# A graph network on one core: clearing the counts, the first products and the turning of edge data are moved between engines and stages

**Profiler page.** The page is one execution under the profiler, slowest core; times in us unless marked ns, Lnnn a source line. Parts: engine busy times, 40 slices in busy tenths (PEclk is TensorE's granted clock), DMA queues, the critical chain, the costliest instruction groups (busy, mean ns, idle before and its releaser), DMA issues. The chain is left out here.

```text
span 2835.9 us, 50524 instructions
## 1 busy us (share of the span) xinstructions
PE 1909.5 (67%) x12996; PEld 1536.8 (54%) x13092; DVE 1726.2 (61%) x4717; ACT 1476.5 (52%) x6018; POOL 1530.9 (54%) x1612
## 2 busy tenths in 40 slices
PE   3666679983788888788888985555555555555552
PEld 2222259982576767667676775444444444444452
DVE  8999975764465655555655456555555555555534
ACT  2333320011575756665666552666666666666650
POOL 3000000012777777777777732777777777777740
PEclk8999999995898988997988795555555555555555
DMA  2000000013555555555555532222222222222210
GB/s 51 2 0 0 0 1 10 2 37 99 156 149 146 147 145 146 147 146 145 146 146 146 144 77 62 70 70 68 69 69 68 69 69 68 69 70 69 68 35 12
DMA packets 160293, 226.50 MB, mean 80 GB/s; under 512 B 85969, under 2 KB 121787, under 8 KB 160203
## 3 DMA queue, kind: packets, MB, share of 16 engines
q0 software_dynamic: 62720, 180.33, 24.0%
q1 hardware_dynamic: 95715, 44.28, 5.9%
q10 hardware_dynamic: 1768, 0.81, 0.1%
HBM read 215.83 MB, written 9.43 MB: 79 GB/s over the span
## 5 line engine op out<-in xcount | busy, mean ns | idle before, releaser
L2519 POOL DMA_INDIRECT mem<-rows_d,src_i x784 | 743.1, 948 | 256.7 <-issue 237.9
L2519 POOL DMA_INDIRECT mem<-kv_d,src_i x784 | 741.6, 946 | 253.3 <-issue 238.7
L3142 ACT ACTIVATE mem<-mem 128x16 f32<-128x16 f32 x3136 | 632.8, 293 | 3.2
L2771 ACT ACTIVATE mem<-psum,ab 128x512 f32<-128x512 f32 x294 | 201.2, 684 | 383.6 <-PE psum L2717 246.7
L3123 PE MATMUL psum<-ident,mem 8*128 8x8 f32 x784 | 183.2, 358 | 271.6 <-DVE mem L3058 271.6
L3123 PEld LDWEIGHTS psum<-ident,mem 8*128 8x128 f32 x784 | 173.9, 322 | 297.9 <-DVE mem L3058 297.9
L2743 PEld LDWEIGHTS psum<-mem 128*128 128x128 f32 x1568 | 279.5, 211 | 96.3 <-issue 88.1
L3035 DVE TENSOR_TENSOR mem<-psum,mem 128x512 f32<-128x512 f32 x98 | 67.8, 692 | 397.2 <-DMA mem<-kv_d,src_i 397.2
L1142 PE MATMUL psum<-mem 128*125 128x500 bf16 x784 | 209.3, 390 | 145.0 <-DVE mem L1129 122.0
L2717 PE MATMUL psum<-mem,abd 128*128 128x512 f32 x392 | 242.0, 702 | 92.6 <-ACT mem L2771 92.6
L1685 POOL MEMSET mem<- 128x6290 f32 x1 | 5.3, 5340 | 536.5 <-DVE xs L1436 536.5
(11 more groups left out here) (340 smaller groups left out, 3387.6 us busy)
## 6 DMA issues: line engine op xcount, KB each, us to landing
mem<-rel_d SPq DMA_DIRECT2D x392, 64.0 KB
mem<-rows_d,src_i POOLq DMA_INDIRECT x784
mem<-kv_d,src_i POOLq DMA_INDIRECT x784
win<-split_d SPq DMA_DIRECT2D x392, 7.5 KB
mem<-flag_d SPq DMA_DIRECT2D x196, 8.0 KB
split_d<-mem SPq DMA_DIRECT2D x12, 187.5 KB
rows_d<-agg SPq DMA_DIRECT2D x3, 627.0 KB
rows_d<-hid SPq DMA_DIRECT2D x3, 627.0 KB
```

The costliest lines, as they stand in the source:

```text
L2519: pool.indirect_dma_start(self.rows[u][:, j, 0:self.width], None, self.tab, bass.IndirectOffsetOnAxis(ap=src_i[:, c:c + 1], axis=0)).then_ ...
L2771: act.activation(to, z, ACT.Relu, bias=ab[:, i:i + 1]).then_inc(out, 1)
L3142: ins = act.activation(out[:, j, c], r[:, j, D + h * HD:D + (h + 1) * HD], ACT.Copy, scale=out[:, j, D + h:D + h + 1])
```

**Old kernel.**

| what | value |
|---|---|
| median of three runs | 2837.19 us (2836.71 to 2843.08) |
| the profiled execution's own time; its span | 2838.1 us; 2835.9 us |
| busy share of PE, DVE, ACT, POOL | 67%, 61%, 52%, 54% |
| issue of the second load of W1 ended; loads of the edge vectors issued | 15.15 us; 15.19 to 16.62 us |
| VectorE's preparation ended (line 326) | 32.75 us |
| TensorE's last work on the nodes' and edges' small products ahead of x (line 344) ended | 25.75 us |
| granted clock, 20 to 40 us; 40 to 60 us; 60 to 80 us | 0.94; 0.64; 1.00 |
| four matmuls of a counting unit (line 1142), at 60 us | 1.05 us |
| eight of them at 48.8 us | 3.59 us |
| ScalarE's two instructions of a unit (lines 1176, 1177), mean | 585 ns, 182 ns |

**Task.**

```python
def _gin_conv(h, src, dst, W, b, num_nodes):
    agg = jax.ops.segment_sum(h[src], dst, num_segments=num_nodes)
    return jax.nn.relu((h + agg) @ W + b)
...
x = _layernorm(x + gin(relu(gin(x, W1, b1)), W2, b2))
x = _layernorm(x + aggregate(relu(aggregate(x))))
x = _layernorm(x + flux_layer(x, nvec=edge_attr_2, edge_index, ...))
x = _layernorm(x + attention(x, edge_index, edge_type_4, edge_bias, ...))
```

**Patch.** GpSimd clears 12 of the 25 rows of counts, ScalarE the other 13 in three portions with copies of zeros. The first products leave the preparation: TensorE makes them ahead of counting's unit 1, ScalarE takes the first BF16 part out of PSUM ahead of unit 2, TensorE subtracts that part in PSUM (`less`) ahead of unit 3, and so on for three parts; GpSimd's splitting is gone. The turning of the two edge vectors and of the edge kinds moves ahead of units 8 to 13 of counting. To place this, the first 16 units of the loop are written out, where it was the first four. The buffer of the turned x (`pairs_t`) moves to `ebias`.

```diff
-    pairs_t = mem[:, o_b:o_b + 13 * NP]
+    pairs_t = ebias[:, :, :].rearrange("p t h -> p (t h)")[:, 0:13 * NP]
...
         @block.gpsimd        # preparation
-            for a0 in range(0, NB * CW // 4, CW // 2):
-                pool.memset(counts_flat[:, a0:min(a0 + CW // 2, NB * CW // 4)], 0.0)
+            for a in range(0, 12):
+                pool.memset(count_rows[:, a, :], 0.0)
...
         @block.vector        # preparation
+            v.memset(zeros[:, :], 0.0)
...
+            v.tensor_scalar(minus_s[:, 0:NP], ident[0:NP, 0:NP], -1.0 / ONE, None, ALU.mult)
...
         @block.tensor        # preparation
-            pe.wait_ge(in_nv, 48)
-            pe.wait_ge(kept_s, 1)
-            turn_rows(lambda k: nv2[:, k, 0, :], (2, 3), nv_turned)
-            pe.wait_ge(x_kept, 1)
-            for q in range(12):
-                pe.matmul(bank[(6, 7, 0)[q // 4]][0:NP, (q % 4) * P:(q % 4 + 1) * P], pairs_t[:, q * NP:(q + 1) * NP],
-                          pair_w1, start=True, stop=True)
-            pe.matmul(bank[1][0:NP, 0:D], pairs_t[0:D, 12 * NP:13 * NP], pair_w1[0:D, 0:D], start=True, stop=True
-                      ).then_inc(x_times, 1)
-            ... (the second vector and the kinds turned)
...
         @block.scalar        # preparation
+            def clear(a0, a1):
+                for a in range(a0, a1):
+                    act.copy(count_rows[:, a, :], zeros[0:NP, 0:1].to_broadcast([NP, CW // 4]))
+
+            clear(12, 17)
             act.wait_ge(turned_d, 1)
...
+            clear(17, 20)
             act.wait_ge(x_turned, 1)
...
-            ... (vectors and kinds kept, first products kept)
+            clear(20, 25)
...
-    def units(eng, step, begin=lambda turn: None):
+    def units(eng, step, begin=lambda turn: None, apart=4):
...
         @block.tensor        # counting
+            def less(k):
+                pe.wait_ge(y_kept, k + 1)
+                for y, b in y_banks():
+                    mm = pe.matmul(y, minus_s[:, 0:NP], xb0[:, b, k * D:(k + 1) * D], start=False, stop=True, skip_group_check=True)
+                mm.then_inc(y_ready, 1)
+            def first_products(): ...  # 13 products of before, into banks 4 to 7
+            def turn_edges(n): ...     # 7 transposes into banks 4 and 5
+            between = {1: first_products, 3: lambda: less(0), 5: lambda: less(1), 8: lambda: turn_edges(0),
+                       10: lambda: turn_edges(1), 12: lambda: turn_edges(2)}
             def step(u):
+                if isinstance(u.n, int) and u.n in between:
+                    between[u.n]()
...
         @block.gpsimd        # counting
             pool.memset(xb0[:, :, 3 * D:3 * D + 1], ONE)
-            then(pool.tensor_copy(x0[0], first_y))
-            then(pool.tensor_tensor(rest_y, first_y, x0[0], ALU.subtract))
-            then(pool.tensor_copy(x0[1], rest_y))
-            pool.tensor_tensor(x0[2], rest_y, x0[1], ALU.subtract)
...
         @block.scalar        # counting
+            def part(k):
+                act.wait_ge(y_ready, k + 1)
+                for y, b in y_banks():
+                    ins = act.activation(xb0[:, b, k * D:(k + 1) * D], y.rearrange("p (b d) -> p b d", d=D), ACT.Copy, scale=ONE)
+                ins.then_inc(y_kept, 1)
+            def keep_edges(n): ...     # two copies out of banks 4 and 5
+            between = {2: lambda: part(0), 4: lambda: part(1), 6: lambda: part(2), 9: lambda: keep_edges(0),
+                       11: lambda: keep_edges(1), 13: lambda: keep_edges(2)}
```

More of the change, by code:

```diff
@@ L230, in build @@
     is_col = [mem[:, o_b + i * wide:o_b + (i + 1) * wide].bitcast(BF16).rearrange("p (j c) -> p j c", j=UT) for i in range(2)]
-    pairs_t = mem[:, o_b:o_b + 13 * NP]
-    sel4, shift, first_row = (mem[:, o_b + 13 * NP + i * P:o_b + 13 * NP + (i + 1) * P] for i in range(3))
-    o_b += max(2 * wide, 13 * NP + 3 * P)
+    pairs_t = ebias[:, :, :].rearrange("p t h -> p (t h)")[:, 0:13 * NP]
+    sel4, shift, first_row = (mem[:, o_b + i * P:o_b + (i + 1) * P] for i in range(3))
+    o_b += 2 * wide
+    minus_s = mem[0:NP, o_b:o_b + 63].bitcast(BF16)
+    o_b += 63
     lastp, iota3, kcol, kmod = (mem[:, o_b + i * 20:o_b + i * 20 + n] for i, n in enumerate((TK, UL - 1, 1, 1)))
@@ L239, in build @@
     assert 3 * T <= at_counts - at_x0
-    first_y, rest_y = hid[:, :, :], agg[:, :, :]
     prep_sems = [sem(f"prep_{n}") for n in (
-        "pads ident_made consts cast_d cast_s cast_t turned_d kept_d turned_s kept_s small based x_turned x_kept x_times "
+        "pads ident_made consts cast_d cast_s cast_t turned_d kept_d turned_s kept_s small based x_turned x_kept "
         "nv_turned nv_kept").split()]
     (pads, ident_made, consts, cast_d, cast_s, cast_t, turned_d, kept_d, turned_s, kept_s, small, based, x_turned, x_kept,
-     x_times, nv_turned, nv_kept) = prep_sems
+     nv_turned, nv_kept) = prep_sems
     in_dst, in_src, in_x, in_nv, in_typ = (sem(f"in_{n}") for n in "dst src x nv typ".split())
@@ L254, in load_tiles @@
         eng.dma_start(to[fr:fr + 1, fk, 0:rest * w], flat[full * c:E * w].rearrange("(r c) -> r c", r=1)).then_inc(s, 16)
+    count_rows = counts_flat.rearrange("p (a n) -> p a n", a=NB)
     with nc.Block() as block:
@@ L286, in _ @@
                 v.memset(w, 0.0)
-            v.memset(zeros[:, :], 0.0)
             v.memset(shift, 0.0)
@@ L349, in _ @@
             pe.transpose(bank[1][0:D, 0:NP], xs[:, NB - 1, :], ident[0:NP, 0:NP]).then_inc(x_turned, 1)
-            pe.wait_ge(in_nv, 48)
-            pe.wait_ge(kept_s, 1)
-            nv2 = nv_rows.rearrange("p k (c d) -> p k d c", d=2)
-            turn_rows(lambda k: nv2[:, k, 0, :], (2, 3), nv_turned)
-            pe.wait_ge(x_kept, 1)
-            for q in range(12):
-                pe.matmul(bank[(6, 7, 0)[q // 4]][0:NP, (q % 4) * P:(q % 4 + 1) * P], pairs_t[:, q * NP:(q + 1) * NP],
-                          pair_w1, start=True, stop=True)
-            pe.matmul(bank[1][0:NP, 0:D], pairs_t[0:D, 12 * NP:13 * NP], pair_w1[0:D, 0:D], start=True, stop=True
-                      ).then_inc(x_times, 1)
[L360 to L364, removed]
         @block.scalar
@@ L1091, in bases @@
             skip_runtime_bounds_check_because="nodes of the graph by the edges' making")[1]
-    def units(eng, step, begin=lambda turn: None):
[L1095 to L1098, removed]
+    def units(eng, step, begin=lambda turn: None, apart=4):
+        for i in range(apart):
+            begin(i)
+            for o in range(TURN):
+                step(Group(i, o))
+        with eng.Fori(apart, NU // TURN) as i:
             begin(i)
@@ L1103, in build, with y_banks @@
     spread, counted, kept_u, added_u = sem("spread"), sem("counted"), sem("kept_u"), sem("added_u")
+    y_ready, y_kept = sem("y_ready"), sem("y_kept")
+    nv2 = nv_rows.rearrange("p k (c d) -> p k d c", d=2)
+    edge_rows = [lambda k: nv2[:, k, 0, :], lambda k: nv2[:, k, 1, :], lambda k: typ_rows[:, k, :]]
+    edge_cols = [nvec[:, :, 0], nvec[:, :, 1], typ_f]
+    def y_banks():
+        for c in range(4):
+            m = min(8, NB - 8 * c)
+            yield bank[4 + c][0:NP, 0:m * D], slice(8 * c, 8 * c + m)
     with nc.Block() as block:
@@ L1137, in _, with first_products, turn_edges @@
         def _(pe):
+            def less(k):
[3 more added lines that the diff above has]
+                mm.then_inc(y_ready, 1)
+            def first_products():
+                for q in range(12):
+                    pe.matmul(bank[4 + q // 4][0:NP, (q % 4) * P:(q % 4 + 1) * P], pairs_t[:, q * NP:(q + 1) * NP],
+                              pair_w1, start=(q % 4 == 0), stop=True, skip_group_check=True)
+                pe.matmul(bank[7][0:NP, 0:D], pairs_t[0:D, 12 * NP:13 * NP], pair_w1[0:D, 0:D], start=True, stop=True,
+                          skip_group_check=True).then_inc(y_ready, 1)
+            def turn_edges(n):
+                pe.wait_ge(y_kept, 3)
+                if n:
+                    pe.wait_ge(nv_kept, n)
+                else:
+                    pe.wait_ge(in_nv, 48)
+                for k in range(TK):
+                    mm = pe.transpose(bank[4 + k // 4][:, (k % 4) * P:(k % 4 + 1) * P], edge_rows[n](k), ident[:, :])
+                mm.then_inc(nv_turned, 1)
+            between = {1: first_products, 3: lambda: less(0), 5: lambda: less(1), 8: lambda: turn_edges(0),
+                       10: lambda: turn_edges(1), 12: lambda: turn_edges(2)}
             def step(u):
+                if isinstance(u.n, int) and u.n in between:
+                    between[u.n]()
                 pe.wait_ge(spread, done(u))
@@ L1166, in _, with keep_edges @@
             firsts = []
+            def part(k):
[3 more added lines that the diff above has]
+                ins.then_inc(y_kept, 1)
+            def keep_edges(n):
+                act.wait_ge(nv_turned, n + 1)
+                act.copy(edge_cols[n][:, 0:4 * P], bank[4])
```

(5 more changed lines are left out.)

**After the run.** The kernel needs nearly the same time, 0.42% less.

| what | before | after |
|---|---|---|
| median of 13 runs each | 2837.19 us | 2822.44 us |
| lowest and highest | 2831.04, 2843.70 | 2816.45, 2831.15 |
| ratio of times, 95% interval | | 0.9958 [0.9947, 0.9969] |
| span of the profiled execution | 2835.9 us | 2817.4 us |
| counting begins (first comparison) | 38.58 us | 26.22 us |

The kernel is 0.4% faster: the ratio stands for 11.9 us, its interval for 8.8 to 15.0 us, and the two medians differ by 14.75 us. The time of one kernel varies by 12 to 15 us from run to run, so a difference of this size is read better from moments in the trace: up to the last addition of counting the changed kernel is ahead by 391.67 - 374.83 = 16.8 us. Such moments vary too, but less; the last experiment gives by how much.

The account below looks back on a forecast made before the run. The prediction took VectorE to bound counting, busy without a gap after its early stalls beside GpSimd, and ScalarE to end the preparation. Its terms, -10 - 8.4 + 5, sum to -13.4 us, giving 2823.8 us, stated as 2824, range 2817 to 2832.

Parts of the forecast that it names:

- What the change was expected to remove: First 60 us: VectorE stands still while GpSimd clears in the preparation (copy 15.88 us) and splits in counting's first unit (9.57 us).
- The preparation, forecast 10 us shorter: Block before counting: VectorE's chain starts 8.8 us earlier, ScalarE ends near 27.5 us instead of 37.5; minus 10 us.
- the prediction's own terms, 21 + 1.8 + 4.3: ScalarE's end of preparation: x's loads may hold it until about 21 us, copying 1.8, clearing five rows 4.3; near 27.5.
- The stall in counting's first unit: Counting's first unit: four comparisons take 9.57 us beside GpSimd's splitting, 1.12 later; the stall goes, minus 8.4 us.
- VectorE's new waiting for TensorE: Counting: TensorE's work moved between VectorE-bound units, clock half there for some microseconds, adds 5 us of VectorE waiting.
- the spare time of each unit: Counting: TensorE has about 0.7 us a unit to spare, which with two buffers absorbs much of the moved work.
- 9.3 us of inserted work: TensorE in counting: first products 3.3 us, two subtractions about 1.5 each, three turnings 1.0 each.
- The way to no gain: Counting: TensorE's moved work all at half clock, 18.6 us, VectorE waiting for all: 2837.4 us; within 0.3% given 0.15.
- The sum: Whole kernel: -10 - 8.4 + 5, or -13.4 us, giving 2823.8 us; no shift expected in later stages.

Follow-up runs that it names:

- the last experiment: Both kernels run once more, nothing changed: the changed kernel 2823.22 us, ratio to the kernel before 0.9951; the kernel before 2836.97 us in one profiled run.

**Why the prediction was right, and where its terms were off.**

**What the change was expected to remove.** The main cause of the gain was taken from the trace of before and the runs bear it out: VectorE stood still while GpSimd worked on SBUF, and the change takes that work off GpSimd. In the preparation a copy of VectorE took 15.88 us and ended 0.08 us behind GpSimd's clearing; after the change it took 7.31 and ended again 0.08 us behind it. With all the clearing put back on GpSimd alone, counting began 8.3 us later (34.49 against 26.22 us). In counting, the first unit's comparisons took 9.57 us beside GpSimd's splitting of the products and 1.12 without it; with 8.9 us of idle work added on GpSimd, which nothing waited for, they took 8.48 us again. The Trainium skill, "SBUF — State Buffer", section "Who interferes with whom", says that a VectorE instruction in a two-port mode, which copies and `tensor_scalar` can enter, shares a pair of ports with GpSimd: whoever issues first holds the pair for its whole instruction, while the other blocks. The ends of the comparisons of the kernel before, some 0.15 us behind the end of an operation of GpSimd, agree with it.

**The preparation, forecast 10 us shorter, came out 12.4 us shorter.** This is the term that was mis-sized. The prediction had ScalarE, which now clears 13 rows and no longer copies the first products and the edge data there, end at 27.5 us, and it ended at 25.12. It had let ScalarE wait for x until about 21 us because x's loads might land late; but TensorE turned x from 17.17 us on with no wait, and ScalarE copied it at 19.71, 1.3 us earlier. The clearing of a row cost ScalarE 0.77 us, not 0.85, which is 0.4 us over the last five rows. And the prediction's own terms, 21 + 1.8 + 4.3, add to 27.1 and not to 27.5. Both parts of the change count here: with the clearing divided and nothing else changed counting began 5.9 us earlier than before, and with everything but that division changed 4.1 us earlier. Together they are worth 12.4 and not the 10.0 of that sum. With the second part alone VectorE ends the preparation. With the first alone ScalarE does, at 31.59 us, and some 1.3 us of that is waiting for TensorE, whose instructions on x and W1 took longer in that run for a reason that is open; so not all of the 2.4 us needs both parts.

**The stall in counting's first unit, forecast to go and give 8.4 us**, went and gave 8.45.

**VectorE's new waiting for TensorE, forecast 5 us**, was 4.0 us above what was there before in one profile (2.94 behind the first products, 0.53 behind each subtraction) and 5.3 in another, where the granted clock stayed at half (1.2 GHz) for some 2.5 us longer and the first products took 4.85 us in place of 3.54. With TensorE's moved work left out, counting took 344.12 us in place of 348.61. The prediction also said that the spare time of each unit would take up part of 9.3 us of inserted work. It took up about half, and the three turnings, 1.0 us each, cost nothing. The pieces themselves came out otherwise than priced: the first products took 3.9 us, with the two small ones at their end, where 3.3 was forecast, and each subtraction 0.91 where 1.5 was. One step was missing from it: each subtraction waits for ScalarE's copy of 1.70 us, and TensorE stood idle for 1.56 us ahead of it. No run separates this idle time from the subtraction itself, so what the two 0.53 us come from stays open.

**The way to no gain**, all of TensorE's moved work at half clock, 18.6 us, with VectorE waiting for all of it, did not come: the granted clock was at half only up to about 31 us, and from 33.55 us on the eight matmuls of two units took 1.91 us, where at half clock four took 1.93.

**The sum.** The trace shows -12.4 - 8.45 + 4.0 = -16.8 us at the end of counting, where the prediction had -13.4. The medians differ by 14.75 us in the first set of runs and by 15.8 in a second one. The first set's ratio stands for 11.9 us and its interval ends at 0.9947, which is 15.0 us, so whether a few microseconds of the 16.8 are given back later isn't settled: the third layer alone took between 950.7 and 959.7 us in eight profiles, and that spread covers it. The prediction had no term for this. That the stated 2824 us lies so near the measured 2822.44 is thus in part luck: the forecast was 3 us too small for the part that the change touches, and the measured times show less than that part gained.

**What to carry to other kernels.**

Where VectorE and GpSimd both work on SBUF, look in the timeline for instructions of VectorE that are many times their usual length and end together with an operation of GpSimd; the profile counts them as busy, so neither the idle times nor the chain of waits shows them. Work moved from GpSimd to ScalarE and TensorE took that stall away here, but moved work pays only as far as the engine that ends the block afterwards has become shorter too: the two halves of the change alone gave 5.9 and 4.1 us, both together 12.4. Work put between the steps of a loop costs what exceeds the slack at that point: seven transposes at a time (1.0 us) were free, and the first products, 3.5 us and partly at half clock, stopped a two-buffer chain for 2.9. Where such a piece waits for another engine, as each subtraction did for 1.56 us, that wait stands in the chain beside the piece's own 0.91 us.

**What the runs showed of the hardware that was not expected.**

- GpSimd's clearings, 12, 13 and 25 of them one behind the other with no wait between, let VectorE's copy through not once: it took 7.31, 15.88 and 16.36 us, each time to the end of the last one. Operations of GpSimd with a semaphore wait between them let one comparison of VectorE through at each gap.
- Not every instruction of VectorE stood still. In the kernel before, the comparison of two operands at line 1125, which started 0.02 us ahead of GpSimd's cast, took its usual 0.69 us. The cast beside it took 2.05 us where the same form took 1.52 later, so here GpSimd seems to be the one that waited. By the same section of the Trainium skill's "SBUF — State Buffer" a VectorE instruction with two inputs in SBUF contends with a GpSimd instruction that reads SBUF; this row agrees. VectorE's fills beside GpSimd's clearing kept their length, 0.17 us.
- The moment at which TensorE's clock rises behind nearly the same idle time (9.1 and 8.6 us) is not the same in each execution: by the clock of each microsecond it was near 31.2 us in one profile of the changed kernel and near 33.7 in another, with TensorE busy since 28.01 and 27.74, which made its 24 first products 3.54 and 4.85 us long. The change put its largest piece of TensorE's work exactly there.
- At full granted clock TensorE's fp32 instructions still came at two lengths. The 12 turnings of x took 2.29 and 1.67 us in two profiles of the kernel before, and the 24 first products 2.89 us there and 4.26 with nothing but the clearing divided (272 and 417 ns each, in the median). What decides between them no run shows.
